# Second layer's second half moved past the next group's first sums, cover turned first, shift added in one pass

### What is the reference?

```python
# layer 0: deformable 3x3 convolution on the group-normalised x
g   = gn(x)
off = pw(dw7x7(g)) + b          # 18 channels: two offsets per tap
msk = pw(dw7x7(g)) + b          # 9 channels: one mask per tap
sampled = bilinear(g, base + off) * msk        # zero outside the picture
x1  = x + einsum("bckhw,ock->bohw", sampled, weight) + bias
# layer 1: Haar details, half size, resized back, 1x1 convolution, batch norm
h   = gn(x1)
e   = concat([h, up(cH(h)), up(cV(h)), up(cD(h))])
y   = einsum("bchw,oc->bohw", e, conv_w)
out = x1 + relu(batchnorm(y) * gamma + beta)
```

### What does the change do?

`second_layer(s-8, 1)` on VectorE goes from behind `combine(s, 8)` to behind `combine(s+1, 0)`; on TensorE its matmuls stay at tap 7. `turn_cover(s)` becomes the first thing TensorE does in group `s`, ScalarE's copy of it goes to the end of group `s-1`, and `add_shift(s)` goes from tap 0 of group `s+1` to tap 4 of group `s`. The operands of `add_shift` change from float32 to float32r. To carry the full precision, both are stacked in three blocks of rows (0, 32 and 64, nine taps each): ScalarE's copy writes all of them rounded, and one VectorE subtraction for each operand (`split_cover`, `split_shift`) writes the rest in one block, so that the one matmul sums high x high, high x rest and rest x high. The cover and mask tiles are written three times side by side for this.

```diff
 # VectorE
+            def split_cover(s):
+                dve.wait_ge(v_copied, s + 1)
+                v.tensor_tensor(v_s[32:32 + K, :], v_ps[32:32 + K, 0:GP], v_s[32:32 + K, :].bitcast(F32), ALU.subtract)\
+                    .then_inc(v_split, 1)
+            def split_shift(b):
+                dve.wait_ge(shift_copied, b + 1)
+                v.tensor_tensor(w_shift[64:KV, b % 2, :], y_ps[64:KV, 0:C], w_shift[64:KV, b % 2, :].bitcast(F32),
+                                ALU.subtract).then_inc(shift_split, 1)
...
                 for k in range(2, K):
+                    if k == 2:
+                        split_cover(s)
                     if k == 2 and s >= 1:
                         finish_x1(s - 1)
                     combine(s, k)
...
-                    if s >= NG + 1 and k in (6, 8):
-                        second_layer(s - NG - 1, (6, 8).index(k))
+                    if s >= NG + 1 and k == 6:
+                        second_layer(s - NG - 1, 0)
...
                 if s + 1 < G:
                     combine(s + 1, 0)
+                if s >= NG + 1:
+                    second_layer(s - NG - 1, 1)
+                if s + 1 < G:
                     if s + LAG + 1 < G:
                         split(s + LAG + 1)
                     combine(s + 1, 1)
 # ScalarE
             def copy_cover(s):
                 act.wait_ge(v_turned, s + 1)
                 if s >= 1:
-                    act.wait_ge(tap_done, K * s)
-                a.copy(v_s[0:K, :], v_ps[0:K, 0:GP]).then_inc(v_copied, 1)
+                    act.wait_ge(tap_done, K * (s - 1) + 5)
+                a.copy(v_s[0:KV, :], v_ps[0:KV, 0:GP]).then_inc(v_copied, 1)
...
-                    if k == 0:
-                        copy_cover(s)
...
+                    if k == K - 1 and s + 1 < G:
+                        copy_cover(s + 1)
 # TensorE
                 for i in range(FULL):
-                    t.transpose(v_ps[0:K, i * P:(i + 1) * P], v_main[:, r, i * K:(i + 1) * K], ident[:])
-                t.matmul(v_ps[0:K, FULL * P:GP], v_tail[:, r, :], two[:], start=True, stop=True).then_inc(v_turned, 1)
+                    t.transpose(v_ps[0:KV, i * P:(i + 1) * P], v_main[:, i, 0:KV], ident[:])
+                t.matmul(v_ps[0:KV, FULL * P:GP], v_tail[:, 0:KV], two[:], start=True, stop=True).then_inc(v_turned, 1)
 
             def add_shift(s):
-                pe.wait_ge(v_copied, s + 1)
-                pe.wait_ge(shift_copied, s // NG + 1)
+                pe.wait_ge(v_split, s + 1)
+                pe.wait_ge(shift_split, s // NG + 1)
...
             for s in range(G):
+                turn_cover(s)
                 for k in range(K):
                     turn_samples(s, k)
                     if k == 0:
                         if s >= 1:
-                            add_shift(s - 1)
                             tap(s - 1, K - 1)
...
                             offsets(s + 1)
-                        turn_cover(s)
                     else:
...
+                        if k == 4:
+                            add_shift(s)
```

More of the change, by code:

```diff
@@ L46 @@
 X1S = NG + 1
+KV = 64 + K
 UH = W // 2
@@ L124, in build @@
         row_f = sb("row_f", [P, TILES])
-        low_v = sb("low_v", [P, 2, TILES])
-        high_v = sb("high_v", [P, 2, TILES])
+        low_v, high_v = above, cell_r
         both_v = sb("both_v", [P, 2, TILES])
@@ L130, in build @@
         wts = sb("wts", [P, RING, 2, 2, TILES])
-        v_main = sb("v_main", [P, RING, MAIN])
-        v_tail = sb("v_tail", [P, RING, K])
+        v_main = sb("v_main", [P, FULL, 3 * 32])
+        v_tail = sb("v_tail", [P, 3 * 32])
         slots = sb("slots", [P, SLOTS, 4, C])
@@ L139, in build @@
         w_sum = sb("w_sum", [P, 3, C])
-        t_wide = sb("t_wide", [P, 3, K])
-        w_shift = sb("w_shift", [P, 2, C])
-        v_s = sb("v_s", [P, GP])
+        t_wide = sb("t_wide", [P, 3, 3 * 32])
+        w_shift = sb("w_shift", [P, 2, C], F32R)
+        v_s = sb("v_s", [P, GP], F32R)
         st_n = sb("st_n", [P, CH, NG, 6])
@@ L185, in build @@
         samp_turned, samp_copied, tap_done = sem("samp_turned"), sem("samp_copied"), sem("tap_done")
-        v_turned, v_copied = sem("v_turned"), sem("v_copied")
+        v_turned, v_copied, v_split = sem("v_turned"), sem("v_copied"), sem("v_split")
+        shift_split = sem("shift_split")
         xres_loaded, x1_ready, x1_stats = sem("xres_loaded"), sem("x1_ready"), sem("x1_stats")
@@ L354, in _ @@
                 nc.gpsimd.memset(win[:].bitcast(F32).rearrange("p m h w -> p (m h w)"), 0.0)
-            nc.gpsimd.memset(v_s[:], 0.0)
-            nc.gpsimd.memset(w_shift[:].rearrange("p a o -> p (a o)"), 0.0)
-            nc.gpsimd.memset(v_tail[:].rearrange("p a k -> p (a k)"), 0.0)
+            nc.gpsimd.memset(v_s[:].bitcast(F32), 0.0)
+            nc.gpsimd.memset(w_shift[:].bitcast(F32).rearrange("p a o -> p (a o)"), 0.0)
+            for wide in (v_main, t_wide):
+                nc.gpsimd.memset(wide[:].rearrange("p a k -> p (a k)"), 0.0)
+            nc.gpsimd.memset(v_tail[:], 0.0)
             nc.gpsimd.memset(eps_s[:], EPS).then_inc(cleared, 1)
@@ L445, in mask_shift @@
                     dve.wait_ge(shift_mm, b)
-                v.tensor_scalar(t_wide[:].rearrange("p a k -> p (a k)"), mask[:].rearrange("p a k -> p (a k)"),
-                                off_ps[:, T4:T4 + 1], None, ALU.mult).then_inc(t_masked, 1)
+                for i in range(3):
+                    last = v.tensor_scalar(t_wide[:, :, 32 * i:32 * i + K], mask[:], off_ps[:, T4:T4 + 1], None, ALU.mult)
+                last.then_inc(t_masked, 1)
+            def split_shift(b):
[6 more added lines that the diff above has]
+                    .then_inc(v_split, 1)
             def split(f):
@@ L510, in weights @@
                 dve.wait_ge(idx_chain, at + 14)
[L511 to L514, removed]
+                if f >= 1:
+                    dve.wait_ge(v_turned, f)
+                three = [q[:, 0:MAIN].rearrange("p (t i k) -> p t i k", t=FULL, i=1).broadcast_to((P, FULL, 3, K))
+                         for q in (cover, pos[:, 2])]
+                v.tensor_tensor(v_main[:].rearrange("p t (i k) -> p t i k", i=3)[:, :, :, 0:K], three[0], three[1], ALU.mult)
+                for half, first, n in ((slice(0, TAIL), 0, PAIRS), (slice(TAIL, P), 1, PAIRS - 1)):
+                    three = [q[half, MAIN:MAIN + n].rearrange("p (i k) -> p i k", i=1).broadcast_to((TAIL, 3, n))
+                             for q in (cover, pos[:, 2])]
+                    last = v.tensor_tensor(v_tail[half].rearrange("p (i k) -> p i k", i=3)[:, :, first:K:2],
+                                           three[0], three[1], ALU.mult)
+                last.then_inc(idx_chain, 1)
                 dve.wait_ge(idx_chain, at + 15)
@@ L648, in _ @@
             weights(0)
+            split_shift(0)
             split(1)
@@ L658, in _ @@
                     if k == 2:
+                        if s % NG == 5 and s // NG + 1 < B:
+                            split_shift(s // NG + 1)
                         if s >= 1:
@@ L844, in copy_shift @@
                     act.wait_ge(tap_done, K * NG * (b - 1))
-                a.copy(w_shift[0:K, b % 2, :], y_ps[0:K, 0:C]).then_inc(shift_copied, 1)
+                a.copy(w_shift[0:KV, b % 2, :], y_ps[0:KV, 0:C]).then_inc(shift_copied, 1)
             act.wait_ge(cleared, 1)
@@ L861, in _ @@
             copy_z(1)
+            copy_cover(0)
             normalise_raw(2)
@@ L926, in shift @@
                 for i in range(3):
-                    ins = t.matmul(y_ps[0:K, 0:C], t_wide[:, i, :], w_sum[:, i, :], start=(i == 0), stop=(i == 2))
+                    ins = t.matmul(y_ps[0:KV, 0:C], t_wide[:, i, 0:KV], w_sum[:, i, :], start=(i == 0), stop=(i == 2))
                 ins.then_inc(shift_mm, 1)
@@ L935, in z_rows @@
                     if f >= LAG:
-                        pe.wait_ge(v_copied, f - LAG + 1)
+                        pe.wait_ge(v_split, f - LAG + 1)
                 for h in range(2):
@@ L982, in turn_cover @@
                 pe.wait_ge(z_copied, min(s + LAG, G))
-                r = s % RING
                 for i in range(FULL):
-                    t.transpose(v_ps[0:K, i * P:(i + 1) * P], v_main[:, r, i * K:(i + 1) * K], ident[:])
-                t.matmul(v_ps[0:K, FULL * P:GP], v_tail[:, r, :], two[:], start=True, stop=True).then_inc(v_turned, 1)
+                    t.transpose(v_ps[0:KV, i * P:(i + 1) * P], v_main[:, i, 0:KV], ident[:])
+                t.matmul(v_ps[0:KV, FULL * P:GP], v_tail[:, 0:KV], two[:], start=True, stop=True).then_inc(v_turned, 1)
             def add_shift(s):
-                pe.wait_ge(v_copied, s + 1)
-                pe.wait_ge(shift_copied, s // NG + 1)
+                pe.wait_ge(v_split, s + 1)
+                pe.wait_ge(shift_split, s // NG + 1)
                 for m in range(CH):
@@ L1009, in second_layer @@
                     pe.wait_ge(y_ready, 2 * h + m)
```

(3 more changed lines are left out.)

### What does the profiler show before the change?

How to read it: one execution, slowest core, us unless ns; L and a number is a source line. 1 busy time by engine, 2 the same in 40 slices (tenths; PEclk the granted TensorE clock), 3 DMA queues, 4 the chain that set the end, 5 groups by cost and what they waited for, 6 DMA issues and landing times.

```text
span 3932.6 us, 48341 instructions
## 1 busy us (share of the span) xinstructions
PE 3566.5 (91%) x15780; PEld 2458.3 (63%) x15780; DVE 2953.3 (75%) x7820; ACT 1927.7 (49%) x4220; POOL 2323.9 (59%) x1804
## 2 busy tenths in 40 slices
PE   5999999999999999999999999999999999998710
PEld 4666666666666666666766666666666667665500
DVE  3888887878777878787877787777777778777542
ACT  2555555454544555545554545454545455544332
POOL 2667766666665667666666566656666557666200
PEclk9999999999999999999999999999999999999965
DMA  4899888888878898888888788887888788888489
GB/s 177 285 326 334 306 310 296 284 282 288 305 271 282 296 308 283 297 281 291 290 292 299 275 284 293 279 293 275 304 287 297 267 277 297 271 295 289 176 321 414
DMA packets 348907, 1137.96 MB, mean 289 GB/s; under 512 B 36976, under 2 KB 108272, under 8 KB 348528
## 3 DMA queue, kind: packets, MB, share of 16 engines
q0 software_dynamic: 254464, 924.96, 68.0%
q1 hardware_dynamic: 94192, 209.91, 14.4%
HBM read 1057.65 MB, written 77.07 MB: 289 GB/s over the span
## 4 chain that ended last, share of the span: by engine, by line
PE 69%; DVE 10%; DMA 8%; issue 7%; POOL 4%; ACT 2%; SPq 0%; ACTq 0%; DVEq 0%
PE bank L975 27%; PE bank L940 21%; PE bank L964 8%; DVE comb L531 7%; PE bank L1002 5%; POOL slots L369 4%; DMA slots<-in_table,idx 3%; PE bank L992 3%; PE bank L1012 3%; DMA result<-slots 1%; DVE ybuf L579 1%; DMA result<-x1r 1%; PE bank L950 1%; DVE st_y L582 1%; ACT z_s L769 1%
## 5 line engine op out<-in xcount | busy, mean ns | idle before, releaser
L369 POOL DMA_INDIRECT slots<-in_table,idx x1792 | 2316.2, 1292 | 1338.1 <-DVE comb L531 837.4
L531 DVE SCALAR_TENSOR_TENSOR comb<-slots,wts,comb 128x256 f32<-128x256 f32 (+1 forms) x5376 | 2171.1, 478 | 199.0 <-ACT comb L783 190.2
L975 PE MATMUL bank<-samp,w_def 128*128 128x448 f32 x4032 | 1604.7, 541 | 0.0
L975 PEld LDWEIGHTS bank<-samp,w_def 128*128 128x128 f32 x4032 | 760.6, 191 | 609.2 <-issue 588.0
L783 ACT ACTIVATE comb<-slots,wts 128x256 f32<-128x256 f32 (+1 forms) x1792 | 818.4, 511 | 496.4 <-DMA slots<-in_table,idx 493.7
L798 ACT ACTIVATE samp<-bank,nrm_n 128x448 f32<-128x448 f32 (+1 forms) x1008 | 584.2, 608 | 865.3 <-PE bank L964 861.9
L940 PE MATMUL bank<-win_h,w_zh 128*128 128x480 f32 x1568 | 643.2, 410 | 11.5 <-DVE slots L614 6.2
L964 PE MATMUL bank<-ident,comb 128*128 128x128 f32 x3584 | 491.0, 278 | 133.2 <-DVE comb L531 103.6
L964 PEld LDWEIGHTS bank<-ident,comb 128*128 128x128 f32 x3584 | 418.7, 143 | 306.3 <-DVE comb L531 149.1
L940 PE MATMUL bank<-win_h,w_zl 128*128 128x480 f32 x1568 | 598.1, 381 | 0.0
L940 PE MATMUL bank<-win_l,w_zh 128*128 128x480 f32 x1568 | 595.9, 380 | 0.0
(11 more groups left out here) (128 smaller groups left out, 1792.8 us busy)
## 6 DMA issues: line engine op xcount, KB each, us to landing
slots<-in_table,idx POOLq DMA_INDIRECT x1792, 6.4
xres<-in_x SPq DMA_DIRECT2D x56, 448.0 KB, 8.3
x_d<-x1r SPq DMA_DIRECT2D x56, 448.0 KB, 10.9
y_d<-ybuf SPq DMA_DIRECT2D x112, 224.0 KB, 4.8
ahead<-in_x SPq DMA_DIRECT2D x49, 448.0 KB, 4.7
raw<-in_x SPq DMA_DIRECT2D x40, 448.0 KB, 4.6
slots<-y_d SPq DMA_DIRECT2D x15, 784.0 KB, 7.5
slots<-x_d SPq DMA_DIRECT2D x10, 784.0 KB, 9.1
```

The costliest lines, as they stand in the source:

```text
L369: pool.indirect_dma_start(slots[0:rows, t % SLOTS, :, :].rearrange("p a c -> p (a c)"), None, table.rearrange("e a c -> e (a c)"), bass.In ...
L531: ins = v.scalar_tensor_tensor(comb[0:rows, t % COMBS, :], slots[0:rows, t % SLOTS, corner, :], wts[0:rows, s % RING, corner // 2, corner ...
L975: ins = t.matmul(out_ps[(2 * s + m) % 3][:, 0:GP], w_def[:, c, k, m * P:(m + 1) * P], samp[:, n % 3, c, :], start=(k == 0 and c == 0), sto ...
```

### What were the times without the change?

| | before |
|---|---|
| median of 3 runs | 3931.96 us (3925.72 to 3934.74) |
| profiled execution, its own time | 3934.47 us |
| profiled execution, span | 3932.6 us |
| PE busy | 3566.5 us, 91% |
| DVE busy | 2953.3 us, 75% |
| ACT busy | 1927.7 us, 49% |
| POOL busy | 2323.9 us, 59% |
| mean granted TensorE clock | 0.964 |

### What was predicted before the run?

The prediction took TensorE, busy for 91% of the span, to bound the kernel. Its terms gave 3932 - 85 - 56 = 3791 us, plus 7 us for new waits: 3798 us, range 3765 to 3845 us.

### Did it help?

Run time went down by 3.8%.

| | before | after |
|---|---|---|
| median | 3933.35 us (4 runs, 3925.72 to 3935.46) | 3781.68 us (4 runs, 3779.34 to 3783.2) |
| ratio | | 0.9617, 95% interval 0.9601 to 0.9634 |
| profiled execution, its own time | 3934.47 us | 3781.84 us |
| profiled execution, span | 3932.6 us | 3780.0 us |
| PE busy | 3566.5 us, 91% | 3474.4 us, 92% |

A forecast was written before the change was run, and what follows sets the result against it.

The forecast's parts named there:

- The waits: TensorE's waits for VectorE's sums at the group boundary: about 85 of 103.6 us go once VectorE's second half stands behind them.
- The shift: TensorE's shift matmuls: two float32r in place of four float32 records save about 1.0 us in each of 56 groups, 56 us.
- The cover turned first: TensorE at the group's start: turning the cover there costs what it cost before, so no gain or loss was counted.
- the split: Added VectorE steps, about 1 us a group, said to fall on an engine 75% busy and end before the next tap's sums.
- New waits: At the group boundary: ScalarE's copy of the cover waiting on TensorE and VectorE waiting on the gathers, 7 us added.
- The other side: Gathers or ScalarE's cover copy hold each group up 3 us more than freed: about 3960 us; chance of slower 0.03.
- The sum: Whole kernel: 3932 - 85 - 56 = 3791 us, plus 7 us for new waits, 3798 us.
- the 0.5 us: TensorE's shift after the change: about 0.5 us for two float32r matmuls and the change of type, against 1.50 us before.

### Why was the prediction right?

The main cause of the measured outcome is a cycle of waits between two engines at each group's end. VectorE stood 5.88 us for TensorE's second product of the second layer, in front of the sums that TensorE needed next, and TensorE then stood 2.29 us for those sums. With VectorE's second half moved behind the sums and nothing else changed, the kernel took 3833.64 us, 95 us less than the 3929.14 us of before. With the product issued one tap earlier instead, VectorE's order untouched, it took 3836.14 us. So it was the stand, and not VectorE's 2.5 us of work, that cost. The remaining 53 us come with the rest of the change: everything but the move gave 3876.44 us.

The profile of before puts VectorE's stand down to `issue`, that is, to nothing that it shows, 46 times and 235.0 us in all. TensorE's rows name the two ends of the cycle in one group:

```profile
DVE ybuf L579 <- issue: 235.0, 46, 5.9
```

```profile
2049.41 1.67 PE L1012 MATMUL bank<-x1r,w_l 128*128 128x448 f32 x4
2057.25 1.09 PE L964 MATMUL bank<-ident,comb 128*128 128x128 f32 x8 [2.29 <-DVE comb L531]
```

The product (`L1012`) ends at 2051.08 us and VectorE's `ybuf` starts at 2051.17; the sums behind it end at 2057.19 and TensorE goes on at 2057.25. That VectorE waited for this product is shown by the run that issued it earlier: there the stand is 1.9 us in all.

**The waits, forecast to give 85 us: right in mechanism, and 10 us too small for the move alone.** The waits on VectorE's sums fell from 103.6 to 22.3 us with the move alone. The forecast took the 47 waits for nearly one in each of the 47 groups that carry a second layer. They are not: 34 of them are this wait at a group's start, 2.29 us each and 78 us in sum; one of 6.9 us stands at the start of the kernel and twelve stand after 3548 us. The equal count is chance. With the move alone all 34 are gone, and 13 waits at the start and the end are left.

What the term left out is what lay behind the waits: the slower clock. Behind the wait shown above the eight turns took 0.93 us from start to start and the shift 1.50 us (2057.25, 2058.18 and 2059.68), 2.43 us together. Behind another wait of the same length it was otherwise (the column in front of the last two is PEclk, the granted clock):

```profile
2517.61 1.97 PE L964 MATMUL bank<-ident,comb 128*128 128x128 f32 x8 [2.29 <-DVE comb L531]
2519.37 2.47 PE L992 MATMUL bank<-v_s,w_shift 128*128 128x448 f32 x4
2521.68 3.17 PE L975 MATMUL bank<-samp,w_def 128*128 128x448 f32 x8
```

```profile
2505.00:2515.00 10.00, 10.00 (x37) 5.94 (x35) 4.08 (x10) 8.71 (x17) 2.60 (x3) 1.00 1.01 388
2515.00:2525.00 10.00, 7.71 (x25) 4.71 (x24) 7.23 (x18) 3.33 (x8) 8.73 (x5) 0.83 0.48 139
```

Turns and shift took 2521.68 - 2517.61 = 4.07 us in place of 2.43 us, 1.64 us more, and the granted clock was 0.83 over the 10 us that hold the wait, in place of 1.00. The clock records of the kernel before hold 18 such stretches at 1.2 GHz between 130 and 3450 us, 64.8 us in all. Twelve of them stand right behind a wait of 2.29 us on the sums, six behind a wait for ScalarE's copy of the samples. With the move alone 6 and 23.9 us are left, none behind a wait on the sums. Idle time (73.6 us less) and half of the slow time (20 us less) make 94 of the 95 us. The Trainium skill (TensorE: Matmul & The Clock Gate, "What's actually happening") says that the slow clock is the default and that activity releases it; the trace agrees in that the slow records stand right behind a wait.

**The shift, forecast to give 56 us: right.** The changed kernel with the shift's operands back in float32 took 3833.60 us, 52 us more. Tap and shift took 4.51 us in place of 3.41 us, which is 62 us over 56 groups; TensorE's idle time was 7 us shorter in that run, and it had 10.2 us at 1.2 GHz in place of 37.5 us between 130 and 3450 us, which offsets a part. The Trainium skill (FP8 and Floating Point Precision, "TensorE Precision Notes") says that a true float32 product takes four passes through the array, high and low halves crossed; here a float32 matmul of 448 columns takes 0.75 us and a float32r one of 480 columns 0.22 us, 3.7 times as much for each column, which agrees. Of its four passes the stacked rows do three in one, since nine taps fill only a small part of the 128 rows.

**The cover turned first, said to cost what it cost before: near for TensorE, and it missed what the order is for.** The turn took 0.63 us before (2063.59 to 2064.22) and 0.45 us after, 10 us less over 56 groups. With the cover turned late again the kernel took 3899.03 us, 117 us more than with the whole change, because the new split of the cover made VectorE stand 229.2 us for ScalarE's copy, in front of the sums of tap 2. So the order keeps the split from costing more than the type gives. What the order would bring without the split was not tried; the 10 us above are all that the rows promise. The prediction put the split down as about 1 us of work on an engine with slack. Its work is that small; its wait would not have been.

**New waits, forecast at 7 us.** TensorE's new wait of the cover on ScalarE's copy of z is 13.3 us, and the wait on the samples' copy fell from 29.6 to 22.5 us: a net of 6 us. The new wait costs more than its length too: behind four of its six occurrences the clock fell, for 23.9 of the 37.5 us at 1.2 GHz that the changed kernel has between 130 and 3450 us. Three of the four are followed at once by a wait for the samples' copy, and no run separates the two.

**The other side, gathers or ScalarE holding each group up,** did not come. The traffic rose from 289 to 301 GB/s in the mean, and ScalarE's wait for gathered tiles fell from 493.7 to 452.7 us. VectorE's wait for ScalarE's first products rose from 190.2 to 243.3 us, on an engine with slack. ScalarE's copy of the cover waits for TensorE 47.6 us in all, less than the 99.5 us of before.

**The sum.** The forecast of 3798 us is 16 us above the 3781.68 us measured. An estimate from the two traces closes most of the gain of 152 us: TensorE's idle time fell by 61 us (172.3 to 111.5 us), half of the slow time that went (64.8 to 37.5 us) is 14 us, the shift is 62 us and the cover 10 us, 147 us together. The forecast gave the waits, less the new ones, 85 - 7 = 78 us; here they are 75 us, but only 61 of these are waits, and the 14 us of the clock had no term. That the two nearly agree is luck. What the forecast was short of is the shift (62 for 56 us), the cover (10 us for nothing) and some 5 us that this estimate does not find.

What stays open is the run with all but the move. The same estimate gives it 72 us for shift and cover, 17 us for fewer stretches at 1.2 GHz (7 with 30.7 us), less 18 us of longer idle time (172.3 to 189.8 us), which makes 71 us; it gained 53 us. No run shows where the other 18 us went.

### What carries over to other kernels?

When engine A waits for B at a fixed place, look at what B stood for just before: if that is A's own product, then either instruction can be moved, and in this case either move took the wait from both. Take the stretch behind each wait of TensorE into the price of the wait, since it may run at the slower clock. A small step added on an engine with slack is priced by what it waits for and by what stands behind it in the order, not by its length.

### What did the runs show that was not expected?

- A wait of TensorE costs more than its length. With the move alone the idle time fell by 73.6 us and the kernel by 95 us.
- The number of stretches at 1.2 GHz does not follow the sum of the waits. With all but the move the waits on the sums were longer in sum (118.3 against 103.6 us), in pieces of 1.84 us at the group's start in place of 2.29 us, and the slow stretches fell from 18 to 7. Of the 34 waits of 2.29 us, 12 had a slow stretch behind them; of 36 waits on the sums of some 1.84 us, none had. The cover stands in front of the wait there. Why the shorter pieces did not meet the slow clock was not tried.
- A float32r matmul behind float32 ones starts early: the tap in front of the shift is followed after 2.66 us (2018.30 to 2020.96) when the shift is in float32r and after 3.01 us (2043.87 to 2046.88) when it is in float32. The first float32r matmul then takes longer (records of 0.71 and 0.36 us), so that two of them behind a tap add 3.41 - 3.01 = 0.40 us. That is what their columns suggest (0.22 us for 480 columns gives 0.41 us for two of 448); the 0.5 us that the forecast put down for the two and the change of type was a little high.
